# An attention layer with an adjacency mask: V's bias by rank rows, the second norm's scale and shift by ScalarE, and an interleaved output projection

## The diff under test

V's bias is added in a rank row of the sources' product, as K's was, and no longer on the context. VectorE's second norm only subtracts the mean and multiplies by the inverse deviation, in one pass; scale and shift are applied by ScalarE to the transposed tile, with one value per partition, into a buffer that both engines then split. For the residual path VectorE applies scale and shift to the rows later, during the feed-forward block. The programs of TensorE, VectorE and ScalarE between the last scores and the feed-forward block are put in another order.

```diff
 # ScalarE
+            elif task[0] == "H":
+                q = task[-1]
+                if q > 1:
+                    wait_taken(act, ("H", q - 2))
+                for k in range(KT):
+                    act.activation(h32(q)[:, k], result[:, k * P:(k + 1) * P], ACT.Identity,
+                                   scale=scale2_col[:, k:k + 1], bias=bias2_col[:, k:k + 1]).then_inc(h32_ok, 1)
+                act.wait_ge(h32_ok, KT * (q + 1))
+                act.copy(h2t[0][:, :, q * P:(q + 1) * P], h32(q)).then_inc(act_took, 1)
...
-            for m in range(PAIRS):
-                act.activation(ctx[0][:, m, cols], sums[:, 0, q % 2, m * P:(m + 1) * P], ACT.Identity,
-                               bias=bv[:, m:m + 1]).then_inc(ctx_ok, 1)
+            act.copy(ctx[0][:, :, q * P:(q + 1) * P], sums[:, 0, q % 2].rearrange("p (m t) -> p m t", m=PAIRS)).then_inc(ctx_ok, 1)
...
         split(0)
+        split(1)
         context(0)
         context(1)
         copy_den()
         context(2)
         context(3)
-        split(1)
-        for q in range(QT):
+        for q in range(QT - 1):
             take(("H", q))
         split(2)
+        take(("H", QT - 1))
 # VectorE; residual(q) and context(q) are as before
-            for m in range(PAIRS):
-                dve.wait_ge(ctx_ok, PAIRS * q + m + 1)
-                dve.scalar_tensor_tensor(ctx[1][:, m, cols], sums[:, 0, q % 2, m * P:(m + 1) * P], bv[:, m:m + 1],
-                                         ctx[0][:, m, cols].bitcast(F32), ALU.add, ALU.subtract).then_inc(ctx_lo_ok, 1)
+            dve.wait_ge(ctx_ok, q + 1)
+            dve.tensor_tensor(ctx[1][:, :, cols], sums[:, 0, q % 2].rearrange("p (m t) -> p m t", m=PAIRS),
+                              ctx[0][:, :, cols].bitcast(F32), ALU.subtract).then_inc(ctx_lo_ok, 1)
...
+        def normalise(q):
+            dve.wait_ge(rstd_ok, QT + q + 1)
+            dve.tensor_scalar(ht[:, q], ht[:, q], mv[:, 1, q, 0:1], rstd[:, q:q + 1],
+                              ALU.subtract, ALU.mult).then_inc(z_ok, 1)
+
+        inverse_den(0)
+        inverse_den(1)
+        context(0)
+        inverse_den(2)
+        context_lo(0)
+        context(1)
+        inverse_den(3)
+        context_lo(1)
+        context(2)
         residual(0)
+        context_lo(2)
+        normalise(0)
+        context(3)
+        context_lo(3)
         residual(1)
-        for q in range(2):
-            less_mean(1, q, scale2)
-        for q in range(2):
-            times_rstd(1, q, bias2)
+        normalise(1)
         residual(2)
         take(("H", 0))
+        normalise(2)
         take(("H", 1))
         residual(3)
-        for q in range(2, QT):
-            less_mean(1, q, scale2)
-        for q in range(2, QT):
-            times_rstd(1, q, bias2)
         take(("H", 2))
+        normalise(3)
         take(("H", 3))
...
-                dve.tensor_tensor(ht[:, q], ht[:, q], x_own[:, q], ALU.add).then_inc(hx_ok, 1)
+                dve.tensor_tensor(ht[:, q], ht[:, q], scale2, ALU.mult).then_inc(end_rows_ok, 1)
+                dve.tensor_tensor(x_own[:, q], x_own[:, q], bias2, ALU.add).then_inc(end_rows_ok, 1)
+                dve.wait_ge(end_rows_ok, QT + 3 * q + 2)
+                dve.tensor_tensor(ht[:, q], ht[:, q], x_own[:, q], ALU.add).then_inc(end_rows_ok, 1)
 # TensorE
-            if i == 0:
-                last = pe.matmul(rank_ps[i][at], bk_at[:, 0:HD], bk_row, start=False, stop=True)
+            row = slice(32 * i, 32 * i + 1)
+            last = pe.matmul(rank_ps[i][at], b_at[row, 0:HD], b_rows[i], start=False, stop=True)
...
-        spread_inverse(0)
-        spread_inverse(1)
+        for q in range(3):
+            spread_inverse(q)
         for q in range(QT):
             for m in range(PAIRS):
                 attention_out(m, q)
             if q == 0:
-                spread_inverse(2)
                 spread_inverse(3)
+            else:
+                if q < 3:
+                    turn(("H", q - 1))
...
         for half in range(2):
-            turn(("H", 2 * half))
-            turn(("H", 2 * half + 1))
+            if half == 1:
+                turn(("H", 2))
+                turn(("H", 3))
             wait_taken(pe, ("H", 2 * half + 1))
             for f in range(2):
                 up(f, slice(half * T // 2, (half + 1) * T // 2))
```

More of the change, by code:

```diff
@@ L360, in sync @@
             sp.dma_start(ht[:, q], ht_rows[q]).then_inc(ht_in, 16)
-        sp.dma_start(mem["cols"][:], io["cols"]).then_inc(cols_in, 16)
+        sp.dma_start(mem["cols"][:], io["cols"][:, 0:5]).then_inc(cols_in, 16)
         load_w(1)
@@ L1218, in fast_regions @@
     sb("ones", [P, HD])
-    sb("cols", [P, 5, KT])
+    sb("cols", [P, 7, KT])
     sb("nm_i", [P, ST + QT], I32)
@@ L1271, in fast @@
     rank_hi = mem["rows"][:, 3].bitcast(F32R)
-    bk_row = mem["rows"][0:1, 4]
+    b_rows = [mem["rows"][at:at + 1, 4] for at in (0, 32)]
     ones_row = mem["rows"][0:1, 3, 0:P]
-    bk_at = edge[0:1, 1].rearrange("p j t -> p (j t)").bitcast(F32)[:, 0:P]
-    bk, bq, bv, scale_col, bias_col = (mem["cols"][:, i] for i in range(5))
+    b_at = edge[0:64, 1].rearrange("p j t -> p (j t)").bitcast(F32)[:, 0:P]
+    bq, scale_col, bias_col, scale2_col, bias2_col = (mem["cols"][:, i] for i in (1, 3, 4, 5, 6))
     rank_w, rank_x, rank_raw = mem["rank_w"], mem["rank_x"], mem["rows"][:, 0]
@@ L1307, in fast, with h32 @@
     pad_ps = acc_ps[:, PAIRS - 1]
+    def h32(q):
+        return sums[:, 1, q % 2].rearrange("p (k s) -> p k s", k=KT)
     def attn_bank(q):
@@ L1339, in fast @@
     edge_ok, scores_ok, exp_ok, prob_ok, pv_ok, added = (sem(n) for n in ("edge_ok", "scores_ok", "exp_ok", "prob_ok", "pv_ok", "added"))
-    seed_ok, acc_ok = (nc.alloc_semaphore("f_" + n) for n in ("seed_ok", "acc_ok"))
+    seed_ok, acc_ok, h32_ok = (nc.alloc_semaphore("f_" + n) for n in ("seed_ok", "acc_ok", "h32_ok"))
     top_row_ok, top_ok, top_turned, top_all, shift_ok = (sem(n) for n in ("top_row_ok", "top_ok", "top_turned", "top_all", "shift_ok"))
@@ L1346, in fast @@
         "f_hi_ok", "f_lo_ok", "up_ok", "gelu_ok", "g_lo_ok", "down_ok"))
-    hx_ok, y_ok, out_ok, out_done, guard_ok, guard_all = (sem(n) for n in (
-        "hx_ok", "y_ok", "out_ok", "out_done", "guard_ok", "guard_all"))
+    y_ok, out_ok, out_done, guard_ok, guard_all = (sem(n) for n in (
+        "y_ok", "out_ok", "out_done", "guard_ok", "guard_all"))
     dve_tasks = [t for t in tasks if t[0] != "V"]
@@ L1510, in sync @@
         sp.wait_ge(ident_ok, 7)
-        sp.dma_start(bk_row, io["bk_row"]).then_inc(cols_in, 16)
+        for i in range(2):
+            sp.dma_start(b_rows[i], io["b_rows"][i:i + 1]).then_inc(cols_in, 16)
         load_adj(0, 0)
@@ L1591, in gpsimd @@
         pool.memset(rank_cols, 0.0).then_inc(ident_ok, 1)
-        pool.memset(bk_at, 0.0).then_inc(ident_ok, 1)
+        pool.memset(b_at, 0.0).then_inc(ident_ok, 1)
         pool.wait_ge(ident_ok, 7)
-        pool.memset(bk_at[:, 2:4], 1.0).then_inc(rank_cols_ok, 1)
-        pool.memset(bk_at[:, 34:36], 1.0).then_inc(rank_cols_ok, 1)
+        pool.memset(b_at[:, 2:4], 1.0).then_inc(rank_cols_ok, 1)
+        pool.memset(b_at[:, 34:36], 1.0).then_inc(rank_cols_ok, 1)
         def inverse_std(n, q):
@@ L1713, in take @@
             wait_filled(act, task)
-            if task[0] in ("TQ", "H"):
+            if task[0] == "TQ":
                 q = task[-1]
-                to = tq[0] if task[0] == "TQ" else h2t[0]
-                act.copy(to[:, :, q * P:(q + 1) * P], result.rearrange("p (k s) -> p k s", k=KT)).then_inc(act_took, 1)
+                act.copy(tq[0][:, :, q * P:(q + 1) * P], result.rearrange("p (k s) -> p k s", k=KT)).then_inc(act_took, 1)
+            elif task[0] == "H":
[7 more added lines that the diff above has]
+                act.copy(h2t[0][:, :, q * P:(q + 1) * P], h32(q)).then_inc(act_took, 1)
             elif task[0] == "K":
@@ L1749, in context @@
             act.wait_ge(ctx_raw_ok, q + 1)
-            cols = slice(q * P, (q + 1) * P)
-            for m in range(PAIRS):
-                act.activation(ctx[0][:, m, cols], sums[:, 0, q % 2, m * P:(m + 1) * P], ACT.Identity,
-                               bias=bv[:, m:m + 1]).then_inc(ctx_ok, 1)
+            act.copy(ctx[0][:, :, q * P:(q + 1) * P], sums[:, 0, q % 2].rearrange("p (m t) -> p m t", m=PAIRS)).then_inc(ctx_ok, 1)
         def copy_den():
@@ L1965, in take @@
                 cols = slice(q * P, (q + 1) * P)
-                dve.tensor_tensor(lo[:, :, cols], result.rearrange("p (k s) -> p k s", k=KT), hi[:, :, cols].bitcast(F32),
+                full = result.rearrange("p (k s) -> p k s", k=KT) if task[0] == "TQ" else h32(q)
+                dve.tensor_tensor(lo[:, :, cols], full, hi[:, :, cols].bitcast(F32),
                                   ALU.subtract).then_inc(dve_took, 1)
@@ L2027, in context @@
             if q > 1:
-                dve.wait_ge(ctx_ok, PAIRS * (q - 1))
-                dve.wait_ge(ctx_lo_ok, PAIRS * (q - 1))
```

(18 more changed lines are left out.)

## The program it belongs to

```python
# x [4096, 512], adj [4096, 4096], h_target [4096, 512], 8 heads of 64
def layer_norm(x, scale, bias):
    mu = jnp.mean(x, axis=-1, keepdims=True)
    var = jnp.mean(jnp.square(x - mu), axis=-1, keepdims=True)
    return (x - mu) * jax.lax.rsqrt(var + EPS) * scale + bias
hs = layer_norm(h_source, ln1_scale, ln1_bias)     # h_source is x
ht = layer_norm(h_target, ln1_scale, ln1_bias)
q = (ht @ Wq + bq).reshape(T, H, HD) / jnp.sqrt(jnp.float32(HD))
k = (hs @ Wk + bk).reshape(S, H, HD)
v = (hs @ Wv + bv).reshape(S, H, HD)
logits = jnp.einsum('thd,shd->hts', q, k)
logits = jnp.where(edge_mask[None] != 0, logits, NEG)
probs = jax.nn.softmax(logits, axis=-1)
ctx = jnp.einsum('hts,shd->thd', probs, v).reshape(T, D)
ht = ht + (ctx @ Wo + bo)
ht = layer_norm(ht, ln2_scale, ln2_bias)
ff = jax.nn.gelu(ht @ W1) @ W2                     # W1 [512, 2048]
return _layernorm(x + ht + ff)                     # the masks are all ones
```

## Baseline

| what | value |
|---|---|
| profiled execution | 589.18 us |
| its span, first to last instruction of the slowest core | 586.9 us |
| busy: TensorE (PE), VectorE (DVE), ScalarE (ACT), GpSimd (POOL) | 93%, 79%, 53%, 12% |
| chain that ended last, by engine | PE 79%, DVE 11%, ACT 4%, issue 3% |
| first reciprocal of the row sums starts | 461.39 us |
| first product with Wo starts | 465.43 us |
| feed-forward, first half of targets starts | 482.27 us |
| feed-forward, second half of targets starts | 489.29 us |
| last product of the feed-forward ends | 570.98 us |

### Its profile

How to read it: one execution, slowest core, us unless ns; L and a number is a source line. 1 busy time by engine, 2 the same in 40 slices (tenths; PEclk the granted TensorE clock), 3 DMA queues, 4 the chain that set the end, 5 groups by cost and what they waited for, 6 DMA issues and landing times.

```text
span 586.9 us, 9266 instructions; the slowest of 8 cores (586.0 to 586.9 us)
## 1 busy us (share of the span) xinstructions
PE 547.1 (93%) x3511; PEld 361.0 (62%) x3511; DVE 463.4 (79%) x560; ACT 313.8 (53%) x393; POOL 71.5 (12%) x61
## 2 busy tenths in 40 slices
PE   4798989999999999999999999999999888999991
PEld 1666556656656655665665666666543467888871
DVE  5877788789999989998998999889889895444443
ACT  2575444656555655665566566566589634343320
POOL 2430001001001000100100010000000133443421
PEclk9999999999999999999999999999999999999996
DMA  8943162423223231222323111310053226000002
GB/s 215 284 130 91 3 162 73 92 56 90 20 75 99 29 92 38 91 40 56 102 23 92 37 38 8 104 37 1 2 183 104 73 68 220 0 2 1 0 1 76
DMA packets 35789, 42.67 MB, mean 73 GB/s; under 512 B 17347, under 2 KB 17347, under 8 KB 35738
## 3 DMA queue, kind: packets, MB, share of 16 engines
q1 hardware_dynamic: 35738, 42.01, 27.0%
HBM read 40.72 MB, written 1.11 MB: 71 GB/s over the span
## 4 chain that ended last, share of the span: by engine, by line
PE 79%; DVE 11%; ACT 4%; issue 3%; DMA 0%; ACTq 0%; POOLq 0%; SPq 0%; POOL 0%; DVEq 0%
PE f_w_ps L2275 27%; PE f_acc_ps L2341 15%; PE f_s_ps L2329 15%; PE f_acc_ps L2446 8%; PE f_acc_ps L2456 4%; PE f_w_ps L2257 3%; PE f_s_ps L2456 3%; DVE f_sums L2012 3%; DVE f_prob L1993 3%; ACT f_prob L1820 2%; PE f_w_ps L2248 1%; PE f_acc_ps L2296 1%; DVE f_stats L1879 1%; ACT f_v L1725 1%; PE f_w_ps L2374 1%
## 5 line engine op out<-in xcount | busy, mean ns | idle before, releaser
L1820 ACT ACTIVATE f_prob<-f_s_ps,f_top,f_x_scale 128x1024 f32<-128x1024 f32 x121 | 146.4, 1210 | 121.5 <-PE f_s_ps L2329 100.7
L2275 PE MATMUL f_w_ps<-f_wkv,f_zt 64*128 64x512 f32 x768 | 181.0, 389 | 0.0
L2275 PE MATMUL f_w_ps<-f_zt,f_wkv 64*128 64x512 f32 x720 | 174.8, 388 | 0.0
L1993 DVE TENSOR_TENSOR f_prob<-f_prob,f_edge 128x1024 f32<-128x1024 f32 x120 | 146.6, 1222 | 33.7 <-ACT f_prob L1820 32.9
L2012 DVE TENSOR_TENSOR f_sums<-f_sums,f_prob 128x1024 f32<-128x1024 f32 x120 | 147.0, 1225 | 5.3 <-ACT f_prob L1820 0.8
L2275 PEld LDWEIGHTS f_w_ps<-f_wkv,f_zt 64*128 64x128 f32 x768 | 136.8, 184 | 11.7
L2275 PEld LDWEIGHTS f_w_ps<-f_zt,f_wkv 64*128 64x128 f32 x720 | 132.3, 184 | 16.1 <-DVE f_kst L1970 0.3
L2341 PE MATMUL f_acc_ps<-f_prob,f_v 128*64 128x512 f32 x512 | 124.0, 605 | 0.0
L2329 PE MATMUL f_s_ps<-f_q,f_kst 64*128 64x512 f32 x726 | 111.1, 408 | 7.5 <-ACT f_prob L1820 6.8
L2329 PEld LDWEIGHTS f_s_ps<-f_q,f_kst 64*128 64x128 f32 x726 | 64.7, 184 | 68.0 <-ACT f_prob L1820 29.8
L2341 PEld LDWEIGHTS f_acc_ps<-f_prob,f_v 128*64 128x64 f32 x512 | 31.1, 136 | 59.7 <-issue 54.5
(11 more groups left out here) (138 smaller groups left out, 464.3 us busy)
## 6 DMA issues: line engine op xcount, KB each, us to landing
f_xt<-in_xt SPq DMA_DIRECT2D x32, 256.0 KB, 4.9
f_adj<-in_adj_t SPq DMA_DIRECT2D x16, 512.0 KB, 5.1
f_w_raw<-in_w SPq DMA_DIRECT2D x4, 2048.0 KB, 13.3
f_z<-in_x SPq DMA_DIRECT2D x28, 256.0 KB, 2.8
f_ht<-in_h_target SPq DMA_DIRECT2D x4, 256.0 KB, 5.6
f_sums<-in_Wq SPq DMA_DIRECT2D x2, 512.0 KB, 8.7
f_v<-in_x SPq DMA_DIRECT2D x1, 1024.0 KB, 11.6
f_sums<-in_Wk SPq DMA_DIRECT2D x2, 512.0 KB, 15.8
```

Of the source, the lines that this page charges most:

```text
L1820: act.activation(prob[:, u % PR], score_banks(u)[:], ACT.Exp, bias=top[:, 3, m:m + 1], scale=scale).then_inc(exp_ok, 2)
L1993: dve.tensor_tensor(prob[:, u % PR], prob[:, u % PR], edge[:, p % 2, j].unsqueeze(1).broadcast_to([P, 2, T]), ALU.mult).then_inc(prob_ok, 1)
L2275: last = pe.matmul(task_bank(task), x, y, start=((part, k, i) == (0, 0, 0)), stop=False)
```

## Forecast, written ahead of the run

No engine is full; a chain of hand-overs, through the second half's start, sets the time. First half -1.3, serial round +4.3, V's bias +1.0 give +4.0 us on 589 to 591: 594.3 us, range 590.0 to 598.5.

## Measured

Slower: a run takes 1.1% more time than it did.

The changed kernel takes 596.63 us (median of 4 runs, 596.16 to 597.43) where the kernel before takes 590.39 (median of 4, 589.16 to 600.85). The ratio is 1.0114, with a 95% interval of 1.0085 to 1.0143: slower by a little over 1%.

A forecast was written before the change was run, and what follows sets the result against it.

The forecast's parts named there:

- the main term: Between the two halves' feed-forward products: the second half waits about 6.7 us where 2.4 stood, +4.3 us in the sum.
- The serial round: Transpose, ScalarE, subtraction, norm, then transpose, ScalarE, subtraction again before the second half: about 6.7 us where 2.4 stood.
- ScalarE's four pieces: Scale and shift on each transposed tile: four pieces of 0.31 plus a copy of 0.60, about 1.9 us.
- The first half: First feed-forward products start about 1.3 us earlier, near 481.0, through shorter norm passes and a single context copy per tile.
- TensorE's clock: No term for it; the first half's products taken at 4.58 us, TensorE running without gaps once the second half starts.
- The product that adds V's bias ahead of the first scores: One two-instruction product on TensorE's chain at the start, priced like K's at 1.00 us: +1.0 us.
- The three row operations per tile: Later row operations during the feed-forward block, claimed to hide under its products; no term in the sum.
- The sum: -1.3 (first half earlier) + 4.3 (late second half) + 1.0 (V's bias) = +4.0 us on 589 to 591.

## Looking back

### Why the prediction was right about the direction and the main term, and wrong in two others

The main cause of the loss is the late second half of the targets. The stretch between the first half's feed-forward products and the second half's grew from 2.65 to 7.61 us, and TensorE's clock, which fell to 1.2 GHz in that wait, made the next 36 products take 7.92 us instead of 5.89: together 7.0 us of a span that grew by 6.9, the rest nearly cancelling. With the former order of the last two tiles and scale and shift on VectorE again, the stretch was 2.84 us on the four cores read there.

- **The serial round was forecast as 6.7 us where 2.4 stood, 4.3 more.** It measured 7.61 over the cores. The mechanism was right: VectorE took tile 2's low part before it normalised tile 3. The order alone is 2.0 of it (7.50 to 5.46 us with the order put back, on four cores). ScalarE's longer share is most of the rest: two tiles of 2.15 us in a row fill what is left, and with its share short as well the stretch fell to 2.84. The size was off in part because ScalarE's four pieces took 1.51 together, 0.38 each, where 0.31 had been reckoned from another operation of the same shape, and because the transposes of tile 3 ran at half clock (1.13 us where 0.67 stands at full clock) on two of the eight cores.

- **The two parts do not add.** With scale and shift on VectorE but the new order kept, the stretch was 7.76 us, no better: the norm's second pass fell beside GpSimd's weight split and took 2.64 us instead of 0.74. The Trainium skill, page "SBUF — State Buffer", section "Who interferes with whom", says that a VectorE instruction with two SBUF inputs contends with a GpSimd instruction that reads SBUF, and that the port pair they share is an exclusive lock. By that rule this pass waits for GpSimd's end, and the trace agrees: it ended 0.55 us after it.

- **The first half was forecast 1.3 us earlier; it came no earlier.** From the first reciprocal to its products it took 20.90 us before and 21.03 after. A run shows one cause, the chain two more. The split of the second weight slice, moved ahead of the context, put GpSimd's work beside VectorE's first context subtraction, which took 1.97 us instead of 0.63; with that split one step later the stretch was 20.29. The new order itself takes time at both ends: the third reciprocal and its spread by TensorE stand ahead of the first product with Wo, which even with that split later came 4.79 us after the first reciprocal instead of 4.03, and the norm of tile 2 stands ahead of the low part of tile 1, which began 0.32 to 0.34 us after ScalarE had finished tile 1, on all eight cores. No run takes these two out. ScalarE's share of 2.15 us per tile ends that long before the low part begins, so by these rows about 0.3 us at most would come back if the norm stood elsewhere. Scale and shift on VectorE would be no remedy here: that form took 23.00.

- **TensorE's clock was not in the sum at all; this step failed.** The forecast took the first half's 24 products at 4.58 us as their price and let the second half's run as before. 4.58 was their price partly at half clock: the granted clock of the kernel before was 0.50, then 0.69 there, and at full clock the same 24 take 3.13. The change moved the fall behind the longer wait: on the mean of the cores 1.12 us came back in the first half and 2.03 were paid in the second. With products that nobody uses added in TensorE's waits, the clock stayed at 2.4 GHz and the 36 products took 5.88 us. The Trainium skill, page "TensorE: Matmul & The Clock Gate", section "Part 1: The HAM clock gate", says that the clock is held at half rate by default and that recent activity releases it. The trace agrees: 0.50 after the wait, 1.00 where the wait was filled. A wait does not always bring the fall, though: ahead of the first half TensorE was idle for the same 2.27 us on all cores of the kernel before, and on two of the eight the clock stayed at 1.00.

- **The product that adds V's bias ahead of the first scores was forecast at 1.0 us on the path, and was.** Its piece in the chain is 1.00 us, and it puts the first scores 1.00 later after K's like product (8.28 us instead of 7.28). Without it the first reciprocal came 1.4 us earlier, of which 1.0 is the product's, and the kernel took 595.29 us.

- **The three row operations per tile were forecast to hide, and did.** From the end of the 36 products to the end of the span both kernels took 91.75 us.

The sum was +4.0 us, to 594.3; the medians give +6.2, to 596.63, and the mean spans of the two profiles +6.9. In the profiles three misses lengthened the time beyond the sum: 2.0 us for the products at the lower clock, 1.4 for the first half that came no earlier, 0.7 for the longer round. The first half's 24 products, 1.1 shorter, took some of that back. That the number came as near as it did is partly luck: the two errors that the clock made had opposite signs.

### What to carry to other kernels

Lay out the consumer's queue against the producers' queues for the last tiles, and look for a tile whose preparation stands behind the whole round of the one before it: the one such pair here cost 2.0 us. When a wait on TensorE is made longer, allow for products at half clock behind it (2.0 us here), and check which clock the durations in the rows were taken at. When work moves between engines, look also at what VectorE will then run beside GpSimd.

### What the runs showed of the hardware that was not expected

- The clock's fall wanders with the waits. The same 24 products took 4.58 us in the kernel before and 3.13 after, the same 36 took 5.88 and 8.05, and with 26 unused products in 7.5 us of waits the 24 took 3.13 and the 36 took 5.88.
- ScalarE's pieces of 128x128 with scale and bias from per-partition columns took 1.51 us for four, and one copy of 128x512 took 0.62: four pieces cost 0.9 us more than one whole copy.
- A VectorE operation of 0.63 to 0.75 us took 1.83, 1.97 and 2.64 us when a GpSimd operation of 2.4 to 2.6 us ran beside it, and each time it ended 0.54 to 0.56 us after GpSimd's.
